# A pair's output projection behind the next pair's probability transposes, and the down product cut into other pieces

### Which function is being tuned?

```python
def _L0_cond_ref(x, condition, ...):                      # the second block has the same frame, without gates
    mod = silu(condition) @ Wada + bada
    sh_a, sc_a, gt_a, sh_m, sc_m, gt_m = jnp.split(mod, 6, axis=1)
    xm = _layernorm(x, g1, be1) * (1.0 + sc_a[:, None, :]) + sh_a[:, None, :]
    x = x + gt_a[:, None, :] * _attention(xm, Wqkv, Wproj, bproj)     # softmax over 64 keys, then @ Wproj
    xm = _layernorm(x, g2, be2) * (1.0 + sc_m[:, None, :]) + sh_m[:, None, :]
    h = gelu(xm @ W1 + b1)                                            # 256 -> 1024
    return x + gt_m[:, None, :] * (h @ W2 + b2)                       # 1024 -> 256, the down product
```

### Which lines change?

Only TensorE's order changes. From the second pair on, `project` of the pair before stands behind `probs_transposes` of the current one, where it stood ahead of it; the last pair's projection keeps its place at the end. The last pair's part, which stood behind the loop, becomes its fourth round. The four token tiles of the down product, eight matmuls each, are cut anew: the pieces ahead of the product with the values, behind it, and behind the transposes of the attention output were 8; 4 and 4 in round two, 4, 2 and 2 in rounds three and four, and become 8; 4 and 4, then 3, 4 and 1, then 2, 4 and 2.

```diff
--- before.py
+++ after.py
@@ -562,56 +562,38 @@
                 if st.mlp:
                     for c in range(MC // 2):
                         up(m, lm, c)
-                for g in range(1, BS // 2):
+                for g in range(1, BS // 2 + 1):
                     if g == 1:
                         scores(n, l, b, 1)
                         if st.mlp:
                             up(m, lm, 4)
                     for s in (2 * g - 2, 2 * g - 1):
                         probs_transposes(n, s)
+                    if g > 1:
+                        project(n, l, g - 2)
+                    if g == 4 and st.nxt and not st.late:
+                        transposes_a(st.nxt[0], after_step=n)
                     if st.mlp and g == 1:
                         up(m, lm, 5)
                     elif st.mlp:
-                        down(m, lm, bm, 0 if g == 2 else 2, 0, MC if g == 2 else 4)
+                        down(m, lm, bm, g - 2 + (g > 2), 0, (MC, 3, 2)[g - 2])
                     for s in (2 * g - 2, 2 * g - 1):
                         pv(n, l, s, before)
                     if g < 3:
                         scores(n, l, b, g + 1)
                     if st.mlp and g == 1:
                         up(m, lm, 6)
-                    elif st.mlp and g == 2:
-                        down(m, lm, bm, 1, 0, 4)
                     elif st.mlp:
-                        down(m, lm, bm, 2, 4, 6)
+                        down(m, lm, bm, g - 1, *((0, 4), (3, 7), (2, 6))[g - 2])
                     for s in (2 * g - 2, 2 * g - 1):
                         attn_transpose(n, s)
                     if st.mlp and g == 1:
                         up(m, lm, 7)
-                    elif st.mlp and g == 2:
-                        down(m, lm, bm, 1, 4, MC)
                     elif st.mlp:
-                        down(m, lm, bm, 2, 6, MC)
-                    project(n, l, g - 1)
-                for s in (6, 7):
-                    probs_transposes(n, s)
-                if st.nxt and not st.late:
-                    transposes_a(st.nxt[0], after_step=n)
-                if st.mlp:
-                    down(m, lm, bm, 3, 0, 4)
-                for s in (6, 7):
-                    pv(n, l, s, before)
-                if st.mlp:
-                    down(m, lm, bm, 3, 4, 6)
-                for s in (6, 7):
-                    attn_transpose(n, s)
+                        down(m, lm, bm, g - 1, *((4, MC), (7, MC), (6, MC - st.late))[g - 2])
+                project(n, l, 3)
                 if st.late:
-                    down(m, lm, bm, 3, 6, 7)
-                    project(n, l, 3)
-                    down(m, lm, bm, 3, 7, MC)
-                else:
-                    if st.mlp:
-                        down(m, lm, bm, 3, 6, MC)
-                    project(n, l, 3)
+                    down(m, lm, bm, 3, MC - 1, MC)
                 if st.nxt and st.late:
                     transposes_a(st.nxt[0], after_step=n)
 
```

### What did one profiled run look like?

The page is one execution under the profiler, slowest core; times in us unless marked ns, Lnnn a source line. Parts: engine busy times, 40 slices in busy tenths (PEclk is TensorE's granted clock), DMA queues, the critical chain, the costliest instruction groups (busy, mean ns, idle before and its releaser), DMA issues.

```text
span 981.6 us, 18819 instructions
## 1 busy us (share of the span) xinstructions
PE 901.8 (92%) x7120; PEld 744.0 (76%) x7120; DVE 683.5 (70%) x1738; ACT 490.6 (50%) x897; POOL 226.5 (23%) x276
## 2 busy tenths in 40 slices
PE   6869969999999999999999999999999999988978
PEld 4757847878778787878878787887778787776867
DVE  4778575795958678595867859596786949666450
ACT  3435517355564636556473645637364554715531
POOL 3347031040402204040220404031040403102010
PEclk9958979999999999999999999999999999997989
DMA  9511020010200002000110002010020000000000
GB/s 302 149 44 44 1 44 1 2 25 2 65 2 20 7 1 65 1 25 1 40 27 1 26 1 66 1 26 1 2 65 2 25 2 26 1 1 1 1 22 22
DMA packets 24554, 28.42 MB, mean 29 GB/s; under 512 B 2000, under 2 KB 22224, under 8 KB 24464
## 3 DMA queue, kind: packets, MB, share of 16 engines
q1 hardware_dynamic: 24464, 27.21, 10.0%
HBM read 22.88 MB, written 4.33 MB: 28 GB/s over the span
## 4 chain that ended last, share of the span: by engine, by line
PE 62%; DVE 16%; issue 12%; ACT 7%; POOL 1%; DMA 1%; DVEq 0%; SPq 0%; ACTq 0%; POOLq 0%
PE bank_l L499 16%; PE bank_l L373 15%; PE bank_o L373 5%; PE bank_t L373 5%; PE bank_s L373 4%; PE bank_t L446 4%; PE bank_o L462 3%; PE bank_s L433 3%; DVE xm_lo L678 3%; DVE row_max L739 2%; ACT L1019 2%; DVE xn L647 2%; DVE tmp_mod L664 2%; PE bank_o L467 2%; ACT probs L993 1%
## 5 line engine op out<-in xcount | busy, mean ns | idle before, releaser
L499 PE MATMUL bank_l<-w,hid 128*128 128x256 f32 x960 | 234.5, 384 | 0.0
L499 PEld LDWEIGHTS bank_l<-w,hid 128*128 128x128 f32 x960 | 172.2, 191 | 20.8
L1019 ACT ACTIVATE hid<-bank_l,cols 128x512 f32<-128x512 f32 x128 | 86.4, 687 | 86.0 <-PE bank_l L373 85.6
L1110 POOL TENSOR_TENSOR rstd_a<-ve_a,half_neg 128x3 f32<-128x3 f32 (+1 forms) x32 | 22.0, 702 | 456.5 <-DVE ve_a L641 456.5
L373 PE MATMUL bank_l<-xm_hi,w_hi 128*128 128x512 f32 x256 | 110.4, 431 | 12.0 <-ACT xm_hi L1027 11.1
L998 ACT ACTIVATE probsT<-bank_t 128x512 f32<-128x512 f32 x128 | 70.2, 596 | 85.0 <-PE bank_t L446 85.0
L739 DVE TENSOR_REDUCE row_max<-bank_s 128x8 f32<-128x512 f32 x128 | 87.4, 683 | 29.3 <-PE bank_s L433 28.8
L373 PE MATMUL bank_l<-xm_hi,w_lo 128*128 128x512 f32 x256 | 103.2, 403 | 0.0
L993 ACT ACTIVATE probs<-probs 128x512 f32<-128x512 f32 x128 | 77.2, 626 | 51.8 <-DVE probs L742 50.6
L760 DVE TENSOR_TENSOR attnT_lo<-bank_o,attnT_hi 128x128 fp32r<-128x128 f32 x128 | 31.9, 286 | 94.9 <-ACT attnT_hi L1004 92.9
L373 PE MATMUL bank_l<-xm_lo,w_hi 128*128 128x512 f32 x256 | 83.9, 409 | 15.2 <-DVE xm_lo L678 15.1
(11 more groups left out here) (144 smaller groups left out, 1765.8 us busy)
## 6 DMA issues: line engine op xcount, KB each, us to landing
gate_a<-gate_table SPq DMA_DIRECT2D x16, 256.0 KB, 5.9
gate_m<-gate_table SPq DMA_DIRECT2D x16, 256.0 KB, 4.2
x_in<-in_x SPq DMA_DIRECT2D x7, 512.0 KB, 5.5
out<-x_attn SPq DMA_DIRECT2D x7, 512.0 KB, 3.2
w<-in_w SPq DMA_DIRECT2D x2, 1024.0 KB, 10.7
hid<-in_w SPq DMA_DIRECT2D x3, 512.0 KB, 3.5
hid<-in_wada SPq DMA_DIRECT2D x1, 1024.0 KB, 7.5
hid<-in_wqkv SPq DMA_DIRECT2D x2, 384.0 KB, 6.0
```

The lines of the kernel that those rows point to most:

```text
L499: mm = pe.matmul(bank[:, 0:D], hid[:, c, t * P:(t + 1) * P], w2[l][:, c, :], start=(c == 0), stop=(c == MC - 1))
L1019: act.activation(hid[:, c, :], bank_l[c % 2][:, :], ACT.Gelu, bias=col(f"b1_{l}", c)).then_inc(gelu_done, 1)
L1110: pool.tensor_tensor(out_[:, at], ve[:, at], half_neg[:, at], ALU.pow).then_inc(done, 1)
```

### What were the times without the change?

| | |
|---|---|
| median of 3 runs | 981.21 us (980.35 to 981.77) |
| the profiled execution's own time | 983.35 us |
| its span in the trace | 981.6 us |
| TensorE (PE) busy | 901.8 us, 92% of the span, granted clock 0.969 on average |
| VectorE (DVE) busy | 683.5 us, 70% |
| ScalarE (ACT) busy | 490.6 us, 50% |
| chain that ended last | PE 62%, DVE 16%, issue 12%, ACT 7% |

### What was predicted before the run?

TensorE was taken to bound the kernel, busy for 92% of the span. The terms were summed as 981.2 - 3 + 5 + 1, about 984.5 us, with a range of 977.5 to 993.

### Faster or slower?

New time over old: 1.0121, so slower.

| | before | after |
|---|---|---|
| median, 4 runs each | 981.49 us (980.35 to 984.07) | 993.74 us (990.89 to 996.54) |
| profiled execution: time, span | 983.35, 981.6 us | 990.89, 989.1 us |
| TensorE busy, mean granted clock | 901.8 us, 0.969 | 896.2 us, 0.979 |
| VectorE busy | 683.5 us | 682.5 us |

The changed kernel is slower: ratio 1.0121, 95% interval 1.0086 to 1.0156, or 12.3 us between the medians. The profiled execution of it is the fastest of its four and that of the kernel before lies 1.9 us above its median, so the two traces show only 7.5 us of that.

A forecast was written before the change was run, and what follows sets the result against it.

The forecast's parts named there:

- TensorE waits 10.6 us for the division and 10.4 us for the normalised input in rounds three and four: Rounds three and four of a step: TensorE waits for VectorE, 10.6 us over 14 waits and 10.4 us.
- VectorE's work of the third of a step's four rounds, from the add of the second pair's projection to the division, starts later: Round three: the projection comes behind eight transposes of probabilities, so VectorE's chain to the division starts 0.87 us later.
- One more down matmul fills 0.24 us of it: Round three: only one more down matmul, about 0.24 us, stands ahead of TensorE's wait to fill the delay.
- The delay goes on to the third projection and the transposes of the next input, and part of it is taken up: Rounds three and four: 0.5 us lost in each of seven steps, 0.2 us in eight of the other block: 5 us.
- Slack takes up part of it: End of round four: the larger down piece takes up part of the delay; VectorE has some slack in the other block.
- 3 us gained from the projections' own waits: Ahead of projections: TensorE's waits for the low part of their input, 3.9 us in 6 places, mostly go, 3 us.
- 1 us lost by a lower clock: Whole kernel: perhaps 1 us more goes in a lower clock after longer waits.

### Why was the prediction right in direction and wrong in size?

The main cause: the changed kernel is 12.3 us slower because TensorE's later projections make VectorE start later on work that TensorE then waits for. In twelve equal steps of the loop TensorE's waits for the divided attention output went from 8.0 to 13.3 us and those for the normalised input of the next step from 1.3 to 10.2 us, 14.2 us together, and these steps took 13.4 us longer at the same busy time. With the second projection alone put back, the kernel took 984.85 us instead of 993.74. With TensorE left as changed and 1.08 us of VectorE's statistics moved into the time in which VectorE idles for that projection, it took 979.87 us, the time of the kernel before. The new pieces of the down product are not the cause: alone they took 981.78 us beside 980.01, and without them the moved projections took 1004.52.

- *TensorE waits 10.6 us for the division and 10.4 us for the normalised input in rounds three and four.* Misread in part: these are sums over the span. In the twelve steps the first was 8.0 us and the second only 1.3; the rest lay ahead of them and behind them.
- *VectorE's work of the third of a step's four rounds, from the add of the second pair's projection to the division, starts later.* Right. Its idle time ahead of the second projection's add went from 0.77 to 1.65 us, 0.88 more where 0.87 was forecast.
- *One more down matmul fills 0.24 us of it.* Too small. One matmul there is two rows of the trace, and its time was taken from one row: with a matmul less ahead the wait grew by 0.43 us. So the wait for the division grew by 0.45 us, not by 0.63.
- *The delay goes on to the third projection and the transposes of the next input, and part of it is taken up.* This step failed. 0.5 us was forecast for a step of block one and 0.2 for one of block two, 5 us over fifteen steps; a pair of steps measured 2.53 us more instead of 0.7, and the twelve steps 13.4 us. The delay was treated as one, but the third projection brings its own. It used to have the eight transposes of the last pair (0.87 us) between itself and the transposes of the next input, and while these and the first six of the next input ran, VectorE added it, took the statistics and normalised the last tile. Now it stands directly ahead of the transposes of the next input, and the wait there rose by 0.87 us in block one and 0.61 in block two. Added to 0.45 for the division that is 1.32 and 1.06 us, of the 1.32 and 1.21 us by which a step grew. That the two waits are separate is shown by moving each projection back alone. With the second put back the wait for the normalised input stayed at 1.09 us in block one and 0.61 in block two. With the third put back it fell to 0.35 and 0 us and the division's stayed; the time did not fall then (996.41 us), since a pair of steps got only 0.89 us shorter and a lower clock took more than that back. With the last tile's normalisation moved ahead of the third projection's add on top of the statistics, this wait was gone too and the kernel took 973.32 us.
- *Slack takes up part of it.* It took up next to nothing. TensorE's only other waits in the twelve steps, at the start of the up product, went from 20.3 to 19.6 us, and busy time there is the same 648 us. On a full engine a lost microsecond comes back only where a later wait of the same engine gets shorter.
- *3 us gained from the projections' own waits.* Right in size: 3.9 us became 1.0. But all these waits lay outside the twelve steps, so there the change had nothing to win. The start and the end of the profiled execution gained 5.9 us together, with a higher clock; how much of that is waits was not separated.
- *1 us lost by a lower clock.* Not in the changed kernel: 0.973 to 0.979 in its four runs, 0.964 to 0.976 in those of the kernel before that were taken beside the experiments.

The terms of the forecast add up to 984.2 us, not 984.5. The direction was forecast for the right reason, VectorE's later start.

The Trainium skill (PSUM — Partial Sum Buffer, Engine vs sequencer instructions) states that the queues of ScalarE, VectorE and GpSimd are strictly first in, first out. The trace agrees: VectorE stood idle for 1.65 us ahead of one add while 1.08 us of statistics behind it had no need of that add, and putting them ahead gained the time.

### What carries over to other kernels?

When work is moved later on a full engine, list every instruction of the other engines that reads it, and for each one the work that stands behind that read in the same queue; each such read can bring a wait of its own. A wait that another engine has while it holds ready work behind it in program order is removed by reordering that engine, and here this brought the changed kernel from 993.74 to 973.32 us, more than TensorE's new order had cost. That does not make the new order on TensorE worth having: VectorE's new order was not tried with TensorE's old one, which had waits of the same kind, 8.0 and 1.3 us in twelve steps. Compare steps of a loop at the full clock before comparing whole times: within a trace such steps of one kind mostly agreed to 0.1 us, where the runs of one kernel lay up to about 10 us apart. And read a wait in the steps of the loop, not over the span, before reckoning with it in every step.

### What did the runs show of the hardware that was not expected?

- A matmul with two float32 operands shows as two rows of TensorE: the program's 512 down matmuls stand as 1024 rows in the kernel before (960 in one bank, 64 in another), while its 512 transposes of the probabilities, float32 too, stand as 512. So x8 in a timeline is four down matmuls: the piece of four takes 1.82 us from start to start (583.21 to 585.03 in the kernel before), about 0.45 us each.
- The clock falls in single steps of the loop, in some kernels more than in others with nearly the same work. In the kernel with the third projection put back the granted clock was 1.00 from 441 to 442 us, which is 2.4 GHz, and 0.50 from 443.5 to 446, which is 1.2 GHz; between the two TensorE had waited 1.30 us, and the same matmul went from one start every 0.24 us to one every 0.43. The Trainium skill (TensorE: Matmul & The Clock Gate, What's actually happening) states the same two levels and no others. The trace agrees, with values between them only as means over a stretch. In that kernel this cost four of eleven steps 1.1 to 2.6 us each, 6.6 us in all, and with the slower start and end hid a gain of about 5 us.
